# A graph layer on one core: one gathered tile in every fourth block by SyncE, column tiles from block 3 on, other list layout, bank clearing by TensorE, another order at the end

## The diff under test

- SyncE fetches one more tile of blocks 12, 16, ..., 100 (23 blocks): 128 DMAs of one row of `y_rows` each, by register addresses, into a buffer of its own (`rows_mixed`). GpSimd gathers 13 tiles for these blocks. SyncE issues 22 of the rows after the edge load and 10 after the output store of every block from 6 on.
- Column tiles begin with block 3 instead of 6; blocks 3 and 4 are copied during blocks 1 and 2, from a first list that is made early and goes through DRAM. During block 3 nothing is copied.
- VectorE copies 116 columns of a block and ScalarE 140, in parts of other lengths; the list is waited for at the beginning of a block.
- The bank of a finished segment is cleared by a matmul of zeros on TensorE instead of a memset on VectorE.
- The update reads `x` from `x_all`, and one DMA a block (`xT_buf`) goes away.
- At the end: the updates of the last blocks move forward inside block 103, the own products of the last three node tiles run before the last sum, and tiles without edges are left out.

```diff
-DVE_CHUNKS = (((16, 12),) * 4,) * 2
-ACT_CHUNKS = (((20, 16),) * 4,) * 2
+DVE_CHUNKS = (((12, 20), (12, 16), (12, 16), (12, 16)),) * 2
+ACT_CHUNKS = (((12, 24), (12, 24), (12, 24), (12, 20)),) * 2
...
+ROW_FIRST = 12
+ROW_EVERY = 4
+ROWS_EDGES, ROWS_STORE = 22, 10
+ROWS_LOADED = 16
+FIRST_ROWS = 6
...
+        LISTED_EARLY = (LISTED - FIRST_COLUMNS) * MOST_TILES
+        early_f = carve(8)[:, 0:LISTED_EARLY]
+        early_i = carve(P).bitcast(I32)
...
+        row_list = carve(2 * P).bitcast(I32).rearrange("p (a n) -> p a n", a=2)
...
+        rows_mixed = carve(2 * GROUP * F).rearrange("p (a n) -> p a n", a=2)
...
+        def tiles_used(group):
+
+            return max(1, tiles_with_edges(group))
...
-            return min(tiles, GROUP - COLUMN_TILES[b % 2]) if b >= LISTED and s == GROUPS - 1 else tiles
+            if s == GROUPS - 1 and has_columns(b):
+                tiles = min(tiles, GROUP - COLUMN_TILES[b % 2] - (b in row_blocks))
+            return tiles
+
+        def rows_of(b, s):
+
+            if s == GROUPS - 1 and b in row_blocks:
+                return rows_mixed[:, row_blocks.index(b) % 2, :]
+            return rows[:, GROUPS * (b % 2) + s, :]
...
-            return LISTED <= b <= LAST_COLUMNS
...
+            return FIRST_COLUMNS <= b <= LAST_COLUMNS
...
+        def copied_during(b):
+
+            return {1: FIRST_COLUMNS, 2: FIRST_COLUMNS + 1, 3: None}.get(b, b + 1 if has_columns(b + 1) else None)
...
-            sp.dma_start(xT_buf[:, slot, :], xT[:, bass.ds(t * NT, NT)]).then_inc(landed, 16)
...
+            def list_rows(k):
+                sp.dma_start(row_list[0:1, k % 2, :], row_list_dram[row_blocks[k]:row_blocks[k] + 1, :])\
+                  .then_inc(row_list_in[k % 2], 16)
+
+            def fetch_rows():
+
+                for k, b in enumerate(row_blocks):
+                    sp.wait_ge(row_list_in[k % 2], 16 * (k // 2 + 1))
+                    if k + 1 < len(row_blocks):
+                        list_rows(k + 1)
+                    if k >= 2:
+
+                        sp.wait_ge(added[GROUPS * (b % 2) + GROUPS - 1], row_blocks[k - 2] // 2 + 1)
+                    for r in range(0, P, ROWS_LOADED):
+                        values = register_values(mybir.EngineType.SP, row_list[0:1, k % 2, r:r + ROWS_LOADED], 0, n_nodes - 1)
+                        for e, value in enumerate(values):
+                            into = rows_mixed[r + e:r + e + 1, k % 2, (GROUP - MOST_TILES - 1) * F:(GROUP - MOST_TILES) * F]
+                            sp.dma_start(into, y_dram[bass.ds(value, 1), :]).then_inc(tile_rows_in[k], 16)
+                            yield
+
+            row_fetches = fetch_rows()
+
+            def some_rows(count):
+                for _ in itertools.islice(row_fetches, count):
+                    pass
+
             def fetch(b):
 
                 sp.wait_ge(z_ready, GROUPS * (b - 2) + GROUPS)
                 sp.dma_start(edge_buf[:, b % 2, :], edgesT[b, :, :]).then_inc(edges_in[b % 2], 16)
-                if b >= LISTED and has_columns(b + 1):
-                    if has_columns(b - 1):
-
-                        sp.wait_ge(dve_columns[(b - 1) % 2], DVE_PARTS[(b - 1) % 2] * column_blocks(b - 1))
-                        sp.wait_ge(act_columns[(b - 1) % 2], ACT_PARTS[(b - 1) % 2] * column_blocks(b - 1))
+                if b >= FIRST_ROWS:
+                    some_rows(ROWS_EDGES)
+                if b >= FIRST_COLUMNS + 1 and has_columns(b + 1):
+
+                    sp.wait_ge(dve_columns[(b - 1) % 2], DVE_PARTS[(b - 1) % 2] * column_blocks(b - 1))
+                    sp.wait_ge(act_columns[(b - 1) % 2], ACT_PARTS[(b - 1) % 2] * column_blocks(b - 1))
                     column_list(b + 1, (b + 1) % 2)
                 if b >= 6:
 
                     sp.wait_ge(fourth_step, FOURTH * (b - 5))
                     node_store(sp, b - 6, b % 2, out_stored[b % 2])
+                if b >= FIRST_ROWS:
+                    some_rows(ROWS_STORE)
...
+            act.wait_ge(early_lists_made, 1)
+            act.dma_start(columns_dram[FIRST_COLUMNS:LISTED, :].rearrange("b (t n) -> (b t) n", n=P), early_i[0:LISTED_EARLY, :])\
+               .then_inc(early_lists_out, 16)
+            act.wait_ge(early_lists_out, 16)
+            for b in range(FIRST_COLUMNS, FIRST_COLUMNS + 2):
+                act.dma_start(column_at[0:1, b % 2, :], columns_dram[bass.ds(b, 1), :]).then_inc(columns_in[b % 2], 16)
...
-                for j in range(GROUP):
+                for j in range(tiles_gathered(b, s)):
                     gather(y_dram, rows[:, slot, :], j, first_idx[:, b, :], GROUP * s + j, gathered[slot])
 
...
+            def clear_segment(t):
+
+                pe.wait_ge(seg_copied, t + 1)
+                pe.matmul(banks[:, seg_bank(t), 0:2 * SEG], nothing[:, 0:P], nothing[:, 0:2 * SEG], start=True, stop=True,
+                          skip_group_check=True)
...
+                        clear_segment(b - LAG - 1)
                         update_tile(b - LAG - 1)
+                    if s == 2 and b == NB - 1:
+                        update_tile(b - LAG)
...
-            for k in range(SUM_LAG):
-                sum_group(NS - SUM_LAG + k, GROUPS - SUM_LAG + k, 1, last_places[k])
-            update_tile(UPDATES - 2)
-            update(UPDATES - 1, [products_of(t)[0] for t in range(REST)],
-                   lambda t: x_all[:, (NB - LAG + t) * NT:(NB - LAG + t + 1) * NT],
-                   lambda t: seg_last[:, t, 0, 0:NT], lambda t: seg_last[:, t, 1, 0:NT])
+            sum_group(NS - 2, GROUPS - 2, 1, last_places[0])
+
+            pe.wait_ge(second_step, SECOND * (UPDATES - 1))
+            for t in range(REST):
+                last = pe.matmul(banks[0:NT, PRODUCTS, t * F:(t + 1) * F], x_all[:, (NB - LAG + t) * NT:(NB - LAG + t + 1) * NT],
+                                 wu[:, 0, :], start=True, stop=True, skip_group_check=True)
+            last.then_inc(own_ready, 1)
+            sum_group(NS - 1, GROUPS - 1, 1, last_places[1])
+
+            pe.wait_ge(roll_done, UPDATES)
+            for t in range(REST):
+                pe.matmul(banks[0:NT, t, F:2 * F], seg_last[:, t, 0, 0:NT], wu[:, 1, :], start=True, stop=True,
+                          skip_group_check=True)
+                last = pe.matmul(banks[0:NT, t, 2 * F:2 * F + 1], seg_last[:, t, 1, 0:NT], ident[:, 0:1], start=True, stop=True,
+                                 skip_group_check=True)
+            last.then_inc(h_ready, 1)
 
             broken = pe.value_load(violation[0:1, 0:1], min_val=0, max_val=1)
             with pe.If(broken != 0):
...
+                                if s == GROUPS - 1 and b in row_blocks:
+                                    dve.wait_ge(tile_rows_in[row_blocks.index(b)], 16 * P)
+                                used = tiles_used(group) * F
+                                dve.tensor_tensor(msg[:, s, 0:used], zp[:, group % ZRING, 0:used], rows_of(b, s)[:, 0:used],
+                                                  ALU.add)\
                                    .then_inc(added[slot], 1)
...
+                            third(b - LAG - 2)
+                            second(b - LAG - 1)
+                            roll(b - LAG)
+                            fourth(b - LAG - 2)
+                        if s == 1:
+                            third(b - LAG - 1)
+                            second(b - LAG)
+                            fourth(b - LAG - 1)
...
-                        if b <= NB - SEGMENTS + LAG:
-                            zero_segments(seg_bank(b - LAG) - 4, seg_bank(b - LAG) - 3)
```

More of the change, by code:

```diff
@@ L25 @@
+import itertools
 from contextlib import ExitStack
@@ L43 @@
 LISTED = 6
+FIRST_COLUMNS = 3
 EPS = 1e-5
@@ L91, in graph_layer @@
     STAGED = YRING * WIDE
-    assert F == P and 0 < REST and REST * F <= 512 and COLS >= 4 * STAGED
+    assert F == P and 0 < REST and REST * F <= BANK - WINDOW and REST <= ZRING and COLS >= 4 * STAGED
     assert NB >= LISTED + 4 and (NB - FIRST) * TILES >= (GROUPS - 1) * GROUP * F
@@ L241, in graph_layer @@
         bias_rows = sem("bias_rows")
+        row_blocks = tuple(range(ROW_FIRST, NB - 2, ROW_EVERY))
+        row_list_in = [sem(f"row_list_in{k}") for k in range(2)]
+        tile_rows_in = [sem(f"tile_rows_in{k}") for k in range(len(row_blocks))]
         rolled = sem("rolled")
@@ L476, in relu @@
             def relu(b):
-                slot = (b + 1) % 2
+                copied = copied_during(b)
+                ahead = copied is not None
+                slot = copied % 2 if ahead else 0
                 at = ACT_FIRST[slot]
-                ahead = has_columns(b + 1)
                 if ahead:
+                    act.wait_ge(columns_in[slot], 16 * column_blocks(copied))
                     values = load_columns(slot, at, ACT_CHUNKS[slot][0][0])
@@ L488, in relu @@
                         if k == 0:
-                            if s == GROUPS - 1 and has_columns(b + 2):
```

(109 more changed lines are left out.)

106 lines of the change are left out of this document (54 added, 52 removed).

## The program it belongs to

```python
msg_in = concat([x[src], edge_attr], axis=-1)        # [212500, 256]
msg = relu(msg_in @ W_msg + b_msg)                   # [212500, 128]
summed = segment_sum(msg, dst, num_segments=n)
counts = segment_sum(ones, dst, num_segments=n)
mean_msg = summed / maximum(counts, 1.0)[:, None]
h = concat([x, mean_msg], axis=-1) @ W_upd + b_upd
h = (h - mean(h)) * rsqrt(var(h) + 1e-5) * gamma + beta
h = relu(h + x)
out = layernorm(x + h)                               # (v - mean) / sqrt(var + 1e-5)
```

## Where the time went without the edit

| | us |
|---|---|
| median of three runs | 1877.01 |
| lowest and highest | 1871.18, 1884.21 |
| the profiled execution's own time | 1873.18 |
| its span in the trace | 1871.3 |
| busy: ScalarE / VectorE / TensorE / GpSimd | 1674.7 / 1620.7 / 1586.8 / 1393.2 |
| mean granted TensorE clock | 0.687 |

### Profiler output for the unedited kernel

How to read it: one execution, slowest core, us unless ns; L and a number is a source line. 1 busy time by engine, 2 the same in 40 slices (tenths; PEclk the granted TensorE clock), 3 DMA queues, 4 the chain that set the end, 5 groups by cost and what they waited for, 6 DMA issues and landing times.

```text
span 1871.3 us, 53888 instructions
## 1 busy us (share of the span) xinstructions
PE 1586.8 (85%) x9686; PEld 1491.0 (80%) x9686; DVE 1620.7 (87%) x13212; ACT 1674.7 (89%) x14707; POOL 1393.2 (74%) x1478
## 2 busy tenths in 40 slices
PE   5988988988888988889888888898888888888886
PEld 5887877878787878878787878787887878787875
DVE  4489999988988898898888988988898889988986
ACT  0269999999999999999999999999999999999993
POOL 7777777777777777777777777777777777777773
PEclk8987577576767576675667576767666676767676
DMA  9744344344344344443444343443443443443442
GB/s 289 258 156 133 111 130 133 111 131 132 111 130 134 109 132 120 121 133 116 125 133 121 120 133 111 130 133 111 130 130 112 130 133 109 132 123 119 132 125 55
DMA packets 124543, 244.83 MB, mean 131 GB/s; under 512 B 44504, under 2 KB 83730, under 8 KB 110786
## 3 DMA queue, kind: packets, MB, share of 16 engines
q1 hardware_dynamic: 75337, 141.69, 22.8%
q0 software_dynamic: 46944, 96.24, 18.9%
q10 hardware_dynamic: 1921, 3.43, 0.6%
HBM read 228.12 MB, written 13.12 MB: 129 GB/s over the span
## 4 chain that ended last, share of the span: by engine, by line
ACT 78%; PE 7%; DVE 5%; issue 4%; ACTq 4%; DMA 1%; DVEq 0%; SPq 0%
ACT acc L464 64%; ACT msg L493 10%; ACTq L331 4%; ACT acc L473 2%; DVE acc L1063 2%; PE banks L665 2%; PE banks L690 2%; ACT stdev L454 2%; PE banks L641 1%; DMA acc<-xT 1%; PE banks L667 1%; DVE msg L1103 1%; DVEq L331 0%; PE banks L694 0%; PE banks L652 0%
## 5 line engine op out<-in xcount | busy, mean ns | idle before, releaser
L566 POOL DMA_INDIRECT rows<-y_rows,src_idx x1371 | 1299.5, 948 | 417.8 <-issue 417.8
L464 ACT ACTIVATE acc<-acc 128x4 uint8 x13968 | 1407.8, 190 | 48.2 <-issue 38.7
L1063 DVE COPY acc<-acc 128x4 uint8 x10864 | 878.0, 198 | 42.5 <-issue 36.7
L690 PE MATMUL banks<-acc,msg 128*128 128x48 f32 x3328 | 628.6, 350 | 246.9 <-ACT msg L493 219.2
L690 PEld LDWEIGHTS banks<-acc,msg 128*128 128x128 f32 x3328 | 609.4, 274 | 285.5 <-issue 284.3
L665 PE MATMUL banks<-wm,edge_buf 128*128 128x128 f32 x3328 | 704.9, 368 | 1.0 <-DVE acc L1133 1.0
L665 PEld LDWEIGHTS banks<-wm,edge_buf 128*128 128x128 f32 x3328 | 599.1, 264 | 17.6 <-issue 1.2
L493 ACT ACTIVATE msg<-msg 128x512 f32<-128x512 f32 x416 | 255.8, 615 | 57.7 <-DVE msg L897 33.4
L1103 DVE TENSOR_TENSOR msg<-banks,rows 128x512 f32<-128x512 f32 x404 | 274.6, 680 | 8.7 <-PE banks L665 6.2
L694 PE MATMUL banks<-acc,ones 128*32 128x48 bf16 x1664 | 130.0, 204 | 0.0
L667 PE MATMUL banks<-wm,acc 128*128 128x128 f32 x388 | 106.2, 370 | 0.0
(11 more groups left out here) (91 smaller groups left out, 755.9 us busy)
## 6 DMA issues: line engine op xcount, KB each, us to landing
edge_buf<-edgesT SPq DMA_DIRECT2D x104, 1024.0 KB
rows<-y_rows,src_idx POOLq DMA_INDIRECT x1371
acc<-xT SPq DMA_DIRECT2D x25, 256.0 KB, 5.5
y_rows<-acc SPq DMA_DIRECT2D x25, 256.0 KB, 5.3
xT_buf<-xT SPq DMA_DIRECT2D x102, 60.0 KB
x_buf<-x_rows SPq DMA_DIRECT2D x102, 60.0 KB
out<-out_buf SPq DMA_DIRECT2D x102, 60.0 KB
acc<-columns_of_blocks SPq DMA_DIRECT2D x97, 1.0 KB
```

The source lines that it names most:

```text
L464: ins = act.activation(x_bytes[:, 4 * to:4 * to + 4], x_bytes[:, bass.ds(value - COLUMN_BASE, 4)], ACT.Copy)
L566: pool.indirect_dma_start(into[:, j * F:(j + 1) * F], None, table, bass.IndirectOffsetOnAxis(ap=indices[:, tile:tile + 1].bitcast(U32), ax ...
L690: pe.matmul(seg_places[:, bass.ds(place, WINDOW)], msg[:, s, j * F:(j + 1) * F], onehot[:, half, GROUP * s + j, :], start=False, stop=(j = ...
L1063: ins = dve.tensor_copy(x_bytes[:, 4 * to:4 * to + 4], x_bytes[:, bass.ds(value - COLUMN_BASE, 4)])
```

## A guess before measuring

ScalarE and GpSimd, nearly balanced, were taken to limit the steady blocks. Copying to 1812 us instead of 1830 plus about 4 us off the tail gave about 22 us, less something for a new limit: 1857 us, range 1838 to 1880.

## Timing with the edit

Change in run time: +1.4%.

The changed kernel takes 1904.99 us, median of four runs (1900.42 to 1907.53), against 1875.55 us for the kernel before in the same comparison. The ratio is 1.0145, with a 95% interval of 1.0106 to 1.0183: slower by about 29 us. The profiled execution took 1907.30 us, its span is 1905.4 us.

A forecast was written before the change was run, and what follows sets the result against it.

The forecast's parts named there:

- the start: Blocks 1 to 3: copying starts at 79 us, two copying blocks take 34 us, block 3 takes 10 us.
- the blocks: Steady blocks: 98 at a period of 17.23 us (1689 us), with ScalarE copying 0.40 us less in each.
- the end: Tail from 1830 to 1867 us: about 4 us shorter, own products and last single update moving ahead of the last sum.
- the early list's trip through DRAM: Before the first transposed rows are copied at 40.12 us: may hold the start up by about 4 us, an estimate.
- block 3, without copies: Early blocks, after two copying blocks: block 3 copies nothing and takes 10 us.
- about even: VectorE in a block: four copies more against bank clearing given to TensorE, taken to balance.
- a new limit: Steady blocks: VectorE or TensorE close behind takes something off the sum of about 22 us, leaving 1857 us.
- The rival: Steady blocks: SyncE's 128 single-row DMAs exceed its idle time, tile or list 0.5 us late a block, 1925 us; slower 0.10.

## Review

### Why the prediction was wrong

The forecast was 1857 us (1838 to 1880), 20 us faster; the kernel became 29 us slower. As three terms, the forecast had the start lose 20 us, 97 blocks win 0.40 us each (39 us) and the end win 4 us. In the spans of the two profiled executions the start lost 36.4 us, the blocks won 4.9 us and the end lost 2.6 us. All three missed.

**The main cause of the slower kernel is the start: column copies from block 1 on.** With the column tiles starting at block 6 again, without their early list and with all else kept, the kernel took 1873.99 us instead of 1904.99: 31 us, more than the whole loss. The prediction had the mechanism (copying stretches the early blocks, and GpSimd must wait for the additions of block 3) and mis-sized the term: 20 us instead of 36 in the profiled executions, whose starts are uncertain by some 8 us (kernels with equal starts differed by that much), and instead of 31 by the medians. Two of its parts were too small.

- It had the copying begin at 79 us, by adding 4 us for the early list's trip through DRAM, an estimate with no row behind it. Copying began at 88.2 us. The trip itself took 4.0 us (40.52 to 44.48), but a table load of ScalarE came behind it, and the first transposed rows were copied at 46.35 us instead of 40.12. Block 1 came at 89.36 us instead of 75.33. With the wait for the list moved behind those rows block 1 came at 83.30 us and the kernel took 1899.30 us, so about 6 of these 14 us are the trip's. The other 8 us arise between the transposed rows and block 1; with the column tiles from block 6 and no early list block 1 came at 74.03 us, so they belong to the early columns, but no run isolates their cause.
- It gave block 3, without copies, 10 us. From the end of the copies of block 2 to the long runs of copies in block 4 it took 19 us (120.2 to 139.3, with twelve copies at 132.45), with TensorE at 0.50 of its clock, that is 1.2 GHz, and busy for 18.86 of the 20 us from 120 to 140; before, block 3 ran at 1.00 (2.4 GHz). Ahead of the fall, from 100 to 120 us, TensorE was busy for 15.71 of 20 us, 19.00 before. Blocks 1 and 2 took 32 us with their copies (88.2 to 120.2), where 34 were forecast.

What all this buys is 6 gathers of 1.25 us on GpSimd, 7.5 us, and GpSimd stood still for 10.1 us between 100 and 120 us.

**The loss was not paid back, because the period did not fall to 17.23 us.** By the period is meant the time of one block. This step took it from ScalarE's 140 copies and GpSimd's 17.2 us, called VectorE's four more copies "about even" with the clearing it gave away, put SyncE's row fetches at nothing in the sum, and allowed some 2 us in all for a new limit. The period came out at 17.61 us, against 17.66 before. Two limits stand in the way, and each was shown by taking it away.

First SyncE. The prediction named it only as the way to the slower side, with 1925 us, and had no duration for a row. A row takes 0.41 us, 32 of them 13 us a block, and with two register loads and four other DMAs a round of SyncE lasts about 17.6 us with no wait in it, so the list of columns leaves late. With one DMA of 128 consecutive rows in place of the 128 (the same bytes, not the rows that the layer needs) the period fell to 17.44 us and the kernel from 1904.99 to 1890.53 us. The rival was real and cost 0.17 us a block, up to the next limit.

Second VectorE. With SyncE out of the way the chain was 73% VectorE's. With column tiles from block 6, one DMA for the rows and VectorE as it was, the kernel took 1857.32 us; with seven copies fewer on VectorE the period came to 17.25 us and the kernel to 1841.26 us. So ScalarE does fit in 17.25 us, but it did not set the period: the prediction set VectorE aside as "even" and never summed its block. The profile before shows it 87% busy over the span and 90% between 600 and 1000 us (358.82 of 400); register loads, which the profile does not count as busy, come on top (in the changed kernel 800 of them, eight a block, with a median of 1.095 us on VectorE's queue, partly behind its copies).

How little the row fetches as built bring is seen when they are taken out: with column tiles from block 6 and all 14 gathers on GpSimd the kernel took 1867.17 us, 0.9968 of the kernel before, and with the fetches 1873.99 us, 0.9975 of it. GpSimd's limit of 17.5 us was traded for SyncE's of 17.6 us.

The Trainium skill says in "Trainium Kernel Development and Optimization", section "Key Constraints", that DMAs issued from different engines share the same 16 DMA engines, and that issuing from several only saves the sequencer's issue time. These runs agree: the DMA engines were as busy as before (mean share 0.40 from 1000 to 1400 us in both kernels), and what the move changed was issue time, 1.25 us less on GpSimd for a tile and 128 x 0.41 = 52 us more on SyncE.

**The end.** The forecast was 4 us won, because own products and the last single update move ahead of the last sum. The stretch behind the last sum did shrink by 4.1 us, but the step put at nothing what this work costs ahead of it: there the stretch from block 101 grew by 6.7 us, and the updates part the last two additions of messages by 4.35 us instead of 2.30. This is from the traces alone.

**What held.** ScalarE and GpSimd did get less work (copies of 13.96 us a block on ScalarE instead of 14.51, where 0.40 us less was forecast, and 23 gathers fewer in the blocks on GpSimd), and GpSimd did wait for the additions of block 3, until 119.6 us where about 115 were forecast. With the start undone, one DMA for the rows and seven copies fewer on VectorE, the period came to 17.25 us, close to the 17.23 us forecast for the change.

### What to carry to other kernels

When two engines are balanced and both are lightened, the gain goes only as far as the third and the fourth: put down a full sum of one period, with register loads and DMA issue included, for every engine, before you forecast a new period. An engine that mostly waits has time to give, but its waits end in something others need on time (here the list of columns): price one instruction of the new kind and multiply, since 32 small DMAs a block can fill a sequencer that looked idle. Work that saves one engine during the start has to be priced on the engines that set the pace there, and a round trip through DRAM put ahead of the first work of a stage moves the whole stage.

### What the runs showed of the hardware

- A single-row DMA (512 bytes) with a register address takes 0.41 us of SyncE: 0.228 us the DMA instruction, 0.04 and 0.03 us two register instructions, the rest gaps. A load of 16 registers from SBUF takes it 1.23 us, 0.077 us a value.
- 128 rows of 512 bytes by 128 DMAs or 64 KB by one DMA leave the same load on the DMA engines (mean busy share 0.40 in both, 800 to 1200 us) but not on the issuer: 52 us against 0.35. The Trainium skill says in "DMA: Bandwidth & Descriptors", section "Bandwidth", beside a table of DMAs issued from GpSimd, that transfers under 64 KB are dominated by descriptors; in this kernel what bound was SyncE's issuing, and no run here shows a limit of the DMA engines by small descriptors.
- GpSimd's indirect gathers came every 1.25 us in two very different stretches of the kernel before: 16 in the 20 us from 20 to 40 us, with the DMA engines at a mean busy share of 0.98, and 320 in the 400 us from 600 to 1000 us, at 0.41.
